# Issuing half of the stack transfers of a four-layer graph network from GpSimd

**Profiler page.** How to read it: one execution, slowest core, us unless ns; L and a number is a source line. 1 busy time by engine, 2 the same in 40 slices (tenths; PEclk the granted TensorE clock), 3 DMA queues, 4 the chain that set the end, 5 groups by cost and what they waited for, 6 DMA issues and landing times.

```text
span 318.1 us, 7504 instructions; the slowest of 8 cores (316.3 to 318.1 us)
## 1 busy us (share of the span) xinstructions
PE 294.5 (93%) x2678; PEld 224.5 (71%) x2678; DVE 250.7 (79%) x626; ACT 226.3 (71%) x535; POOL 61.0 (19%) x112
## 2 busy tenths in 40 slices
PE   6899787999999999899989899999996999999993
PEld 6478656577677677799855677579875667878772
DVE  2788947999986978899995589888979659965734
ACT  1278343999988689946787178993898869897721
POOL 1200100230000105537700011535851000000000
PEclk9799999999999999999999999999999999999998
DMA  6990004435350091000000720035000080910001
GB/s 158 287 301 17 0 1 108 93 83 117 70 130 4 14 189 64 2 2 4 3 2 0 152 48 3 0 83 120 2 2 3 7 190 3 198 35 3 33 2 66
DMA packets 14890, 20.68 MB, mean 65 GB/s; under 512 B 2307, under 2 KB 7686, under 8 KB 14854
## 3 DMA queue, kind: packets, MB, share of 16 engines
q1 hardware_dynamic: 14854, 20.20, 26.2%
HBM read 6.56 MB, written 1.05 MB: 24 GB/s over the span
## 4 chain that ended last, share of the span: by engine, by line
PE 77%; ACT 7%; DVE 5%; POOL 4%; issue 3%; DMA 2%; SPq 1%; POOLq 0%; DVEq 0%; ACTq 0%
PE ptrans L1085 15%; PE pmisc L1048 9%; PE pscore L1078 8%; PE pout L1112 8%; PE pmisc L1040 7%; PE pmisc L1093 5%; PE ptrans L1182 5%; PE pmisc L1163 4%; ACT probs L696 3%; PE pmisc L1154 2%; PE pmisc L1011 2%; PE pmisc L1022 2%; PE pscore L1154 2%; PE pscore L1171 2%; PE pmisc L1126 2%
## 5 line engine op out<-in xcount | busy, mean ns | idle before, releaser
L696 ACT ACTIVATE probs<-probs,shift 128x512 f32<-128x512 f32 x128 | 91.5, 718 | 10.3 <-DVE shift L832 10.1
L832 DVE CUSTOM_DVE_ANT_0 probs<-pscore,mask 128x512 f32<-128x512 f32 x128 | 84.0, 686 | 15.5 <-issue 10.5
L1085 PE MATMUL ptrans<-ident,probs 128*128 128x128 f32 x544 | 78.4, 275 | 7.2 <-ACT probs_t L705 4.7
L1085 PEld LDWEIGHTS ptrans<-ident,probs 128*128 128x128 f32 x544 | 63.2, 141 | 26.8 <-ACT probs L696 10.1
L705 ACT ACTIVATE probs_t<-ptrans 128x512 f32<-128x512 f32 x94 | 54.2, 594 | 11.0 <-PE ptrans L1085 10.0
L1078 PE MATMUL pscore<-stack 96*128 96x512 f32 x128 | 53.1, 466 | 0.8 <-DMA stack<-split 0.4
L530 POOL TENSOR_TENSOR rstd<-vare,power 128x4 f32<-128x4 f32 x8 | 8.1, 1014 | 128.2 <-DVE vare L777 128.2
L1112 PE MATMUL pout<-probs_t,val 128*32 128x256 f32 x512 | 30.7, 382 | 0.0
L902 DVE SCALAR_TENSOR_TENSOR edges<-pscore,steep_sj,edge_t 128x512 bf16<-128x512 f32 x40 | 27.0, 742 | 1.5 <-PE pscore L1171 1.0
L1078 PEld LDWEIGHTS pscore<-stack 96*128 96x128 f32 x128 | 22.2, 190 | 6.3 <-issue 3.1
L1182 PE MATMUL ptrans<-part,edges 128*128 128x66 bf16 x768 | 25.7, 193 | 0.4 <-ACT part L662 0.4
(11 more groups left out here) (139 smaller groups left out, 480.3 us busy)
## 6 DMA issues: line engine op xcount, KB each, us to landing
stack<-split SPq DMA_DIRECT2D x96, 128.0 KB, 2.4
probs_t<-in_adj SPq DMA_DIRECT2D x2, 1024.0 KB, 11.8
x<-in_x SPq DMA_DIRECT2D x4, 256.0 KB, 4.9
result<-hn SPq DMA_DIRECT2D x4, 256.0 KB, 2.2
w_v<-in_wv SPq DMA_DIRECT2D x2, 256.0 KB, 8.5
w_qk<-in_wg SPq DMA_DIRECT2D x1, 512.0 KB, 4.2
ot<-in_w0t SPq DMA_DIRECT2D x1, 256.0 KB, 4.4
w_s<-in_w SPq DMA_DIRECT2D x1, 256.0 KB, 5.4
```

The lines of the kernel that those rows point to most:

```text
L696: sc.activation(buf[:, :], buf[:, :], ACT.Exp, scale=-1.0, bias=shift[g][:, step[2]:step[2] + 1], accum_out=sums[g][:, b, t, head:head + 1 ...
L832: vec.tensor_tensor_reduce(out=probs[turn(step, SCORES) % RING][:, :], in0=pscore[turn(step, SCORE_BANKS) % 3][:, :], in1=mask[g][:, t, :] ...
L1085: last = nc.tensor.transpose(dst[:, P * c:P * c + P], src[:, P * c:P * c + P], ident[:, :])
```

**Old kernel.**

- time, median of 3 runs (range): 321.16 us (320.78 to 321.70)
- the profiled execution's own time: 319.95 us
- its span, slowest of 8 cores (all cores): 318.1 us (316.3 to 318.1)
- TensorE matmul busy: 294.5 us, 93%
- TensorE weight loads busy: 224.5 us, 71%
- VectorE busy: 250.7 us, 79%
- ScalarE busy: 226.3 us, 71%
- GpSimd busy: 61.0 us, 19%, 112 instructions
- mean granted clock of the slowest core: 0.990
- chain that ended last, by engine: TensorE 77%, ScalarE 7%, VectorE 5%, GpSimd 4%, issue 3%, DMA 2%, SyncE's queue 1%

**Computes.**

```python
q, k, v = heads(h @ Wq), heads(h @ Wk), heads(h @ Wv)      # 8 heads of 32
scores = einsum('bhnd,bhmd->bhnm', q, k) / sqrt(32)
attn = softmax(where(adj, scores, -inf))
out = einsum('bhnm,bhmd->bhnd', attn, v)
# layer 1: relu(out) @ Wo;  layer 3: a sigmoid gate over [out, h] mixes out and h
```

**Modification.** Of the four heads of a group, SyncE issues the transfers of the first two, and GpSimd those of the last two, with the same waits ahead of them. The delays of GpSimd's steps are reduced to six kinds, so that the steps not named stand at their place in the table. `bias` goes 28 places forward, which puts it ahead of `qk:3.0.1` and behind `qk:2.1.1`.

```diff
-    "pool": {"ad": 4, "bc": 13, "bias": 12, "cn": 9, ... "qk": 5, ... "stats": 11, ... "y": 8, "z2": -1},
+    "pool": {"stats": -2, "pc": 1, "xa": 6, "xb": -1, "xp": 2, "bias": -28},
...
     # SyncE
-                    for head in range(4):
+                    for head in range(2):
                         for r, (first, apart) in enumerate(((0, 2), (0, 3), (1, 1))):
                             rows_h = slice(32 * head, 32 * head + 32)
                             sp.dma_start(stack[b][32 * r:32 * r + 32, :, head, :].bitcast(F32),
...
     # GpSimd, between "stats" and "bias"
+                if kind == "qk" and step[3] == 1:
+                    b = step[2]
+                    pool.wait_ge(S["hi_ready"], done("hi_ready", step))
+                    pool.sem_inc(carried, 1)
+                    pool.wait_ge(S["lo_ready"], done("lo_ready", step))
+                    pool.sem_inc(carried, 1)
+                    last = [s for s in users("sc") if unpack(s[2])[0] == b and PLACE[s] < PLACE[step]]
+                    if last:
+                        pool.wait_ge(S["scores_made"], done("scores_made", last[-1]))
+                    for head in range(2, 4):
+                        for r, (first, apart) in enumerate(((0, 2), (0, 3), (1, 1))):
+                            rows_h = slice(32 * head, 32 * head + 32)
+                            gp.dma_start(stack[b][32 * r:32 * r + 32, :, head, :].bitcast(F32),
+                                         split[rows_h, first:first + apart + 1:apart, :].bitcast(F32))\
+                                .then_inc(stacked[b][head], 16)
```

**Forecast.** TensorE, busy 93% of the span, was taken to bound the kernel. A gain of 0 to 1 us and small GpSimd delays were to about cancel: 321.6 us against 321.16, range 319.8 to 326.

**Outcome.** The edit cost 4.2% of the run time.

The time went from 320.88 us (median of 5, 320.51 to 321.70) to 334.77 us (median of 5, 333.43 to 335.42). The ratio is 1.0416, with a 95% interval of 1.0383 to 1.045; by the medians the kernel is slower by 13.9 us. The time lies above the range of 319.8 to 326 us.

The account below looks back on a forecast made before the run.

Parts of the forecast that it names:

- The whole group would land some 3.6 us sooner if GpSimd issues as fast: Stack transfers: twelve issues take about 7.2 us on SyncE, six on each queue about 3.6 us, so the group lands sooner.
- The time to land: Stack transfers: each lands 2.4 us after its issue, which takes 0.598 us on SyncE.
- The first head, which SyncE still issues as before: Score matmuls: part of TensorE's 1.5 us of idle time in three waits belongs to this head, whose issue stays the same.
- The gain of at most 1 us: TensorE's waits for stack transfers before the score matmuls, 1.5 us in all: the change saves 0 to 1 us.
- The price of an issue on GpSimd: GpSimd's six added issues per group: cost in no row; at 0.6 us each, or twice that, nothing is delayed.
- an issue of 2 us on GpSimd: Strongest slow case: six issues take twelve us, 3.5 us too long at the bias and head steps; half hidden gives 326.
- The room of 8.5 us: GpSimd's bias step, from the write to `split` at 66.22 to the `rb` copy at 80.19: allows 1.4 us an issue.
- the 2.5 us: GpSimd's step at 119.05: about this much too long if an issue takes 2 us there; part of 9.5 us in all.

**Why the prediction was wrong.**

**The main cause.** A group is twelve transfers, three for each of four heads. Those of the last two heads, issued at once from a second queue, take DMA engines away from those of the first two heads, for which TensorE waits. On core 7, which kept its clock, TensorE's idle time ended by these transfers rose from 2.0 us to 22.1 us (weight loads and matmuls both counted), and its span by 10.1 us. The score matmuls alone waited 9.5 us instead of 0.3, at four of the eight groups of transfers, and the span grew there. Two runs bracket this. With everything issued by SyncE, but the heads mixed so that the first two came nearly as late as with the change (5.0 and 8.8 us after the first issue, against 5.2 and 9.4), the kernel took 332.67 us, against 321.08 before and 334.77 with the change. With the change kept, but GpSimd's half held until SyncE had issued its own, it took 322.27 us, against 320.24 before.

**"The whole group would land some 3.6 us sooner if GpSimd issues as fast": this step failed.** GpSimd issues even faster (0.533 us against 0.589), yet in the fifth group SyncE's sixth transfer, issued at 181.37, landed 6.02 us later, 9.3 us after the group's first issue. Before, the last of twelve landed about 9.3 us after it too (an estimate from eleven issues of 0.63 us and 2.4 us to land). So twice the rate of issue brought the group no gain. The time to land was taken from a trace with one queue and kept as a constant. But in the stretches that matter the DMA engines were 0.87 to 0.99 busy with that one queue. The 26% on the page, an average over the span, does not show it, and the prediction had no term for transfers that share the engines.

The Trainium skill, page "DMA: Bandwidth & Descriptors", section "Issuing engines are not separate DMA queues", says that transfers of different issuing engines run on the same 16 DMA engines and interleave, and that issuing from several of them saves issue time only. The trace agrees: with both queues at work on the fifth group the share of the 16 DMA engines was 0.89 to 1.10, and over the run transfers landed after 5.2 us on SyncE's queue and 4.4 us on GpSimd's (slowest core), against 2.4 us before. Here the issue time saved was worth nothing, and sharing the engines put the later heads beside the first two. How much of it hurts depends on the order: with the transfers alternating between both engines in the order of the heads, and landing after 4.4 and 4.8 us, the kernel took 324.36 us against 320.24.

**"The first head, which SyncE still issues as before": this step failed with it.** Issued as before is not landed as before: in the fifth group the first head could be used 5.2 us after the group's first issue instead of 3.7, the second 9.4 instead of at most 5.8. The gain of at most 1 us and the zero for these heads became a loss of 10 us on that core.

**The price of an issue on GpSimd.** The prediction gave slower a chance of 0.4, but for another reason: an issue of 2 us on GpSimd. That did not happen. Six issues took 3.2 to 3.6 us on core 7. GpSimd's bias step, which now stands behind six of them, ended at 76.8, and VectorE's copy into `rb`, which needs it, ran at 82.85. With the new order of GpSimd's steps alone, and no transfer from it, the kernel took 320.66 us against 321.08, a ratio of 0.9988 (0.9959 to 1.0016); with all twelve transfers on GpSimd, 323.51 us, 1.0066 (1.0029 to 1.0102). So neither its order nor its issues carry the loss. Two readings in the prediction's working on GpSimd were off, without weight for the outcome. The room of 8.5 us that it counted for the bias step starts at a write to `split` at 66.22; that write is the second group's and not the third's, but the bias step does stand behind the second, so the room is right. And the 2.5 us that it added ahead of a GpSimd step of layer 2 at 119.05 don't follow from the 11.77 us for which GpSimd was idle there; they come out only from the end of the fourth group's last write at 109.50, which the prediction doesn't name.

**A part on top.** The slowest core sets the time, and the slowest cores after also had a lower clock. In the profiled execution the slowest core lies 5.7 us above core 7; in each of the other four runs after, too, the slowest core is the one with the lowest clock (0.971 to 0.979). In the profiled execution, core 6 (first) and core 7 over the same stretch, in windows of 4 us (columns: stretch, its length, busy time of TensorE's matmuls, its weight loads, VectorE, ScalarE and GpSimd with counts, granted clock, DMA share, GB/s):

```profile
58.00:62.00 4.00, 1.48 (x5) 0.87 (x4) 1.51 (x5) 1.52 (x4) 0.00 (x0) 0.75 0.34 81
62.00:66.00 4.00, 4.00 (x10) 2.05 (x8) 2.98 (x13) 2.00 (x5) 0.66 (x1) 0.50 0.00 0
```

```profile
58.00:62.00 4.00, 4.00 (x21) 2.77 (x21) 3.15 (x13) 2.66 (x7) 0.00 (x0) 1.00 0.00 0
62.00:66.00 4.00, 3.67 (x19) 2.23 (x17) 3.98 (x12) 3.72 (x10) 1.03 (x1) 1.00 0.01 2
```

On core 6 TensorE waited 2.5 us for the second head up to 60.84, and the clock then stood at 0.50, the lower of its two levels (1.2 instead of 2.4 GHz), from 62 to 66; core 7 waited 2.3 us and kept 1.00. By the writes to `split` ahead of the first and second groups, this stretch cost core 6 4.9 us more than before and core 7 2.6. Six of the eight cores lost clock here (a mean of 0.72 to 0.86 from 58 to 70), and cores 3 and 7 kept 1.00; before, all eight kept 1.00 from 48 to 68. So the fall came with the longer waits, but their length alone does not tell the cores apart: core 3 waited 2.5 us for the second head as core 6 did. What decides it no run isolated.

**What stays open.** Issuing from both engines in the order of the heads left 4.1 us (324.36 against 320.24), of which the slowest core's matmuls waited 3.1 us for landings. The half held back left 2.0 us. What else they consist of was not tried.

**What to carry to other kernels.**

Before moving transfers to a second issuing engine, look at the share of the DMA engines in the stretch where they run, not over the span: where it is near 1, as here (0.87 to 0.99), a second queue may do no more than change who is served first. Then what counts is the time at which the consumer's first data lands, so urgent transfers go ahead of the others, in one queue or with the second one held until the first has issued. A time to land read from a trace with one queue is no constant: here it went from 2.4 to 4.6 us.

**What the runs showed of the hardware.**

- A group of twelve transfers of 128 KB within the on-chip memory moved at 193 to 215 GB/s with one queue and 191 to 281 GB/s with two, with the DMA engines 0.87 to 1.10 busy as the profile counts it.
- GpSimd issued these transfers in 0.533 us each against 0.585 to 0.598 for SyncE, and with its half kept apart in time they landed in 2.5 us against 2.4, so its path was not slow by itself here. All twelve on it landed in 3.5 us.
- With the transfers of both engines alternating in the order of the heads, SyncE's issues stretched to 0.990 us at the median, while GpSimd's stayed at 0.536. With the change itself SyncE's stayed at 0.589, though the DMA engines were about as busy in the fifth group (0.89 to 1.10 against 0.87 to 1.03); what held SyncE back no run shows.
